# A mixture-of-experts stage cut into pairs of blocks and single blocks, with rows loaded already split and transposed

**Profiler page.** One profiled execution on the slowest core, in us unless ns is written; L12 is line 12 of the kernel. 1 busy time (PEld: TensorE's weight loads), 2 busy tenths in 40 slices (PEclk: granted clock), 3 DMA queues, 4 the chain that ended last, 5 costly groups with the idle time before them and its releaser, 6 DMA issues.

```text
span 478.9 us, 9857 instructions
## 1 busy us (share of the span) xinstructions
PE 411.0 (86%) x2876; PEld 317.9 (66%) x2877; DVE 319.3 (67%) x895; ACT 198.8 (42%) x339; POOL 142.2 (30%) x133
## 2 busy tenths in 40 slices
PE   3989899779898654039999999999999999999991
PEld 1345547436465543028888888888888888888880
DVE  2104755876769575917777777777777777777771
ACT  0214956775667464203443343333333434343330
POOL 8200300304253446800333222222223333222222
PEclk9999999999989975559999999999999999999997
DMA  7930037227534715240233332222222233332211
GB/s 241 327 117 0 22 117 247 90 88 237 203 121 130 258 65 167 78 144 1 46 50 67 53 53 44 46 44 44 44 44 44 44 49 62 56 54 44 44 22 23
DMA packets 32482, 43.46 MB, mean 91 GB/s; under 512 B 3088, under 2 KB 27920, under 8 KB 32336
## 3 DMA queue, kind: packets, MB, share of 16 engines
q1 hardware_dynamic: 19840, 27.24, 19.5%
q0 software_dynamic: 8880, 12.69, 13.8%
q10 hardware_dynamic: 3744, 3.31, 2.0%
HBM read 28.45 MB, written 14.78 MB: 90 GB/s over the span
## 4 chain that ended last, share of the span: by engine, by line
PE 73%; DVE 11%; ACT 4%; issue 4%; DMA 4%; POOL 2%; SPq 1%; POOLq 1%; DVEq 0%; ACTq 0%
PE o_ps L653 25%; PE s_ps L633 12%; PE t_ps L633 12%; PE proj L473 5%; PE s_ps L507 4%; PE o_ps L526 4%; PE proj L621 3%; PE proj L465 3%; DVE w2l L953 2%; PE proj L494 2%; POOL rows L404 2%; DMA xt<-rows 2%; PE proj L481 2%; PE t_ps L517 1%; DMA w2l<-ctxT 1%
## 5 line engine op out<-in xcount | busy, mean ns | idle before, releaser
L436 POOL DMA_INDIRECT out<-y,idx x46 | 72.5, 1576 | 196.7 <-DVE y L1189 189.7
L826 ACT ACTIVATE g<-s_ps,b_sb,down 128x256 f32<-128x256 f32 x92 | 46.9, 560 | 157.1 <-PE s_ps L633 157.1
L653 PE MATMUL o_ps<-w2h,gl 128*128 x368 | 100.3, 273 | 0.0
L653 PE MATMUL o_ps<-w2h,gh 128*128 x368 | 100.3, 273 | 0.0
L653 PE MATMUL o_ps<-w2l,gh 128*128 x368 | 100.3, 273 | 0.0
L1157 DVE TENSOR_SCALAR gh<-g,up 128x512 f16<-128x512 f32 x92 | 44.8, 486 | 40.9 <-ACT g L826 40.1
L1159 DVE SCALAR_TENSOR_TENSOR gl<-g,up,gh 128x512 f16<-128x512 f32 x92 | 69.1, 751 | 3.3
L826 ACT ACTIVATE g<-t_ps,b_sb,down 128x256 f32<-128x256 f32 x92 | 46.9, 559 | 13.5 <-PE t_ps L633 13.5
L404 POOL DMA_INDIRECT rows<-send,place x32 | 39.1, 1222 | 34.2 <-DVE place L1010 25.6
L653 PEld LDWEIGHTS o_ps<-w2l,gh 128*128 128x128 f16 x368 | 36.0, 98 | 4.2
L653 PEld LDWEIGHTS o_ps<-w2h,gl 128*128 128x128 f16 x368 | 36.0, 98 | 4.2
(11 more groups left out here) (160 smaller groups left out, 681.8 us busy)
## 6 DMA issues: line engine op xcount, KB each, us to landing
staged<-W1T SPq DMA_DIRECT2D x8, 1024.0 KB
staged<-W2T SPq DMA_DIRECT2D x8, 1024.0 KB
xt<-rows SPq DMA_DIRECT2D x23, 260.0 KB, 2.7
rows<-send POOLq DMA_DIRECT2D x8, 260.0 KB, 8.2
out<-x_sb ACTq DMA_DIRECT2D x4, 512.0 KB
w2l<-ctxT SPq DMA_DIRECT2D x4, 256.0 KB
x_sb<-x SPq DMA_DIRECT2D x2, 512.0 KB, 10.6
x_sb<-x ACTq DMA_DIRECT2D x2, 512.0 KB, 5.3
```

What stands on the lines that cost most here:

```text
L436: pool.indirect_dma_start(out=out, out_offset=bass.IndirectOffsetOnAxis(ap=idx[:, u, r:r + 1], axis=0), in_=y2[:, u, r, :], in_offset=None ...
L653: i = nc.tensor.matmul(y_ps[r][:, 0:D], l[:, m, r * P:(r + 1) * P], w[:, bass.ds(e, 1), m * D:(m + 1) * D].rearrange("p a n -> p (a n)"), ...
L826: i = nc.scalar.activation(g[:, m, :], h_ps[s][:, (m % MQ) * TR:(m % MQ + 1) * TR], ACT.Gelu, bias=b1_sb[:, bass.ds(e, 1), m:m + 1].rearra ...
```

**Old kernel.**

- time, median of 3: 478.15 us
- span of the profiled execution: 478.9 us
- TensorE busy: 411.0 us (86%)
- TensorE weight loads: 317.9 us (66%)
- VectorE busy: 319.3 us (67%)
- ScalarE busy: 198.8 us (42%)
- GpSimd busy: 142.2 us (30%)
- TensorE busy in 190 to 226 us: 15.56 us, mean granted clock 0.62
- TensorE busy in 250 to 462 us: 211.80 of 212 us, granted clock 1.00

**Reference program.**

```python
def _L0_xattn_ref(image_features, text_features, Wq, bq, Wk, bk, Wv, bv):
    query = jnp.einsum('bqi,ih->bqh', image_features, Wq) + bq
    key = jnp.einsum('bkt,th->bkh', text_features, Wk) + bk
    value = jnp.einsum('bkt,th->bkh', text_features, Wv) + bv
    scores = jnp.einsum('bqh,bkh->bqk', query, key) * scale
    weights = jax.nn.softmax(scores, axis=-1)
    return jnp.einsum('bqk,bkh->bqh', weights, value)

def _L0_ffn_ref(x, Wr, W1, b1, W2, b2):
    B, S, H, M, E, K = (4, 512, 256, 1024, 8, 2)
    logits = jnp.einsum('bsh,eh->bse', x, Wr)
    probs = jax.nn.softmax(logits, axis=-1)
    top_v, top_i = jax.lax.top_k(probs, K)
    top_v = top_v / jnp.sum(top_v, axis=-1, keepdims=True)
    out = jnp.zeros_like(x)
    for e in range(E):
        w_e = jnp.sum(jnp.where(top_i == e, top_v, 0.0), axis=-1)
        h = jnp.einsum('bsh,mh->bsm', x, W1[e]) + b1[e]
        h = jax.nn.gelu(h, approximate=False)
        y = jnp.einsum('bsm,hm->bsh', h, W2[e]) + b2[e]
        out = out + y * w_e[..., None]
    return out

x = x + _L0_xattn_ref(_layernorm(x, axis=-1), ctx_768, Wq, bq, Wk, bk, Wv, bv)
x = x + _L0_ffn_ref(_layernorm(x, axis=-1), Wr, W1, b1, W2, b2)
```

**Patch.** Rows are stored in the table as a float16 high and a float16 low part (split once by GpSimd) and loaded with a transposing DMA, so TensorE transposes and VectorE's split of the tile's input are gone. The loads of a row's gates and token number are separate. The tiles are cut into 5 early pairs, whose expert and rows are known from the first three batches, 11 late pairs, and 7 single blocks of 128 rows (two to a tile, the last alone): 39 blocks where there were 46. The last batch's transposes, logits and ranks run between the first tiles, and its rows are sent after the second tile's scatter. The order on TensorE is: first product of tile t+1, then second product of tile t, with two buffers of the gelu's halves. The second gate comes from a power on GpSimd in place of an exponential on ScalarE. The loops over tiles are unrolled.

```diff
+EARLY = -(-(2 * (B - 1) * LQ - E * (TR - 1)) // TR)
+BLOCKS = (2 * N - EARLY * TR + E * (P - 1)) // P
+SINGLES = E - 1
+PAIRS = (BLOCKS - SINGLES) // 2
+LATE = PAIRS + SINGLES
+SLOTS = EARLY + LATE
...
+def expert_tiles():
+    pairs = [(s,) for s in range(EARLY + PAIRS)]
+    singles = list(range(EARLY + PAIRS, SLOTS))
+    return pairs + [tuple(singles[k:k + 2]) for k in range(0, SINGLES, 2)]
...
+            def load_rows(t):
+                if t >= XB:
+                    sp.wait_ge(h_full, QUARTERS * (t - XB + 1))
+                if t >= MB:
+                    sp.wait_ge(added, 16 * BEFORE[t - MB + 1])
+                wide = TR if is_pair(t) else P
+                for r, slot in enumerate(TILES[t]):
+                    first = sp.value_load(row_of[0:1, slot:slot + 1], min_val=0, max_val=E * REGION - wide)
+                    sp.dma_start_transpose(xT[:, t % XB, :, r * P:r * P + wide],
+                                           rows[bass.ds(first, wide), 0:D].bitcast(F16)).then_inc(xt_in[t % XB], 16)
+                    sp.dma_start(xm[:, t % MB, r:r + wide // P, :],
+                                 rows[bass.ds(first, wide), D:ROW].rearrange("(h p) d -> p h d", p=P)).then_inc(meta_in[t % MB], 16)
+
             sp.wait_ge(tables_ready, 1)
+            sp.wait_ge(pads_set, 16 * E)
+            sp.wait_ge(sent[0], 16 * QT * 4)
+            sp.wait_ge(sent[1], 16 * QT * 2)
+            load_rows(0)
+            load_rows(1)
...
+            def split_rows(b):
+                pool.wait_ge(xn2_ready, b + 1)
...
+                nc.gpsimd.tensor_copy(high, xn2[:]).then_inc(row_split, 1)
+                pool.wait_ge(row_split, 2 * b + 1)
+                nc.gpsimd.tensor_tensor(low, xn2[:], high, ALU.subtract).then_inc(row_split, 1)
+
+            def second_over_first(b):
+                pool.wait_ge(gap_ready, b + 1)
+                nc.gpsimd.tensor_tensor(ratio[:], euler[:], gap[:], ALU.pow).then_inc(ratio_ready, 1)
...
+            scatter(0)
+            second_over_first(B - 1)
+            scatter(1)
+            send_rows(B - 1, 0)
+            send_rows(B - 1, 1)
...
+            def hidden(t, experts):
+                pe.wait_ge(xt_in[t % XB], rows_in(t))
+                wide = TR if is_pair(t) else P
                 for m in range(MC):
+                    if t and m % MQ == 0:
+                        pe.wait_ge(g_ready, (t - 1) * QUARTERS + (m // MQ + 1))
+                    for r, e in enumerate(experts):
+                        k = 0
+                        for w, x_at in ((w1h, 0), (w1h, DC), (w1l, 0)):
+                            for c in range(DC):
+                                at = c * M + m * P
+                                to = (m % MQ) * TR + r * P
+                                i = nc.tensor.matmul(h_ps[m // MQ][:, to:to + wide],
+                                                     w[:, bass.ds(e, 1), at:at + P].rearrange("p a n -> p (a n)"),
+                                                     xT[:, t % XB, x_at + c, r * P:r * P + wide],
+                                                     start=(k == 0), stop=(k == 3 * DC - 1))
...
+            hidden(0, now)
+            turn_normal(B - 1)
+            logits(B - 1)
+            for t in range(NTILES):
+                then = None
+                if t + 1 < NTILES:
+                    if t + 1 == EARLY:
+                        pe.wait_ge(tables_ready, 2)
+                    then = experts_of(t + 1)
+                    hidden(t + 1, then)
+                if t == 0:
+                    ranks(B - 1)
+                second(t, now)
+                now = then
```

On VectorE the last part of the attention stage becomes:

```diff
             aggregate(1, B - 1, stats2_ready, ln2_var)
+            early_table()
             scale(UNITS - 3)
-            ln2_apply(B - 1)
             low(UNITS - 4)
             scale(UNITS - 2)
-            route_logits(B - 1)
-            route_first(B - 1)
-            route_second(B - 1)
-            route_gates(B - 1)
-            route_places(B - 1)
             low(UNITS - 3)
+            scale(UNITS - 1)
             low(UNITS - 2)
-            scale(UNITS - 1)
...
             low(UNITS - 1)
...
+            ln2_apply(B - 1)
+            now = splits(0)
             dve.wait_ge(b2_in, 16)
+            route_logits(B - 1)
+            route_first(B - 1)
+            route_second(B - 1)
+            for t in range(NTILES):
+                then = splits(t + 1) if t + 1 < NTILES else None
+                results(t, now)
+                now = then
+                if t == 0:
+                    route_gates(B - 1)
+                    route_places(B - 1)
+                if t == 1:
+                    late_table()
```

More of the change, by code:

```diff
@@ L15 @@
+import math
 from contextlib import ExitStack
@@ L32 @@
 EPS = 1e-5
+LEAST = -3e38
 SCALE = float(D) ** -0.5
@@ L123, in build @@
         nextrow = sb("nextrow", [P, B + 1, E])
[L124 to L127, removed]
+        expert_of = sb("expert_of", [P, SLOTS], I32)
+        row_of = sb("row_of", [P, SLOTS], I32)
+        rank_of = sb("rank_of", [P, SLOTS])
+        again = sb("again", [P, SLOTS])
+        have, whole, units, pairs = (sb(name, [P, E], I32) for name in ("have", "whole", "units", "pairs"))
@@ new lines, in build @@
+        send = [sb(f"send{k}", [P, QT, ROW]) for k in range(2)]
+        stats = sb("stats", [P, 2, NT, 6])
+        mv = sb("mv", [P, 2, NT, 2])
+        vare = sb("vare", [P, 2, NT])
+        rstd = sb("rstd", [P, 2, NT])
+        lg = sb("lg", [P, QT, E])
+        less_top, first_at, first_one, others, second_at, second_one, next_at = (
+            sb(name, [P, QT, E]) for name in
+            ("less_top", "first_at", "first_one", "others", "second_at", "second_one", "next_at"))
+        place_of = sb("place_of", [P, 2, QT, E])
@@ L129, in build @@
+        top, gap, ratio, first8, second8, exp_sum, exp_inv = (
+            sb(name, [P, QT]) for name in ("top", "gap", "ratio", "first8", "second8", "exp_sum", "exp_inv"))
+        place_sum = sb("place_sum", [P, 2, QT])
+        chosen = sb("chosen", [P, QT, E], BF16)
+        place = sb("place", [P, B, 2, QT], I32)
+        xm = sb("xm", [P, MB, 2, META])
+        gates = sb("gates", [P, 4, 2])
         attn = ExitStack()
@@ L259, in build @@
         added = sem("added")
[L260 to L263, removed]
+        xt_in = [sem(f"xt_in{i}") for i in range(XB)]
+        meta_in = [sem(f"meta_in{i}") for i in range(MB)]
         h_full = sem("h_full")
@@ L330, in _ @@
+            for t in range(EARLY, NTILES):
+                load_rows(t)
+            sp.wait_ge(spare_set, 16)
             sp.wait_ge(stored, 16 * B)
[L331 to L350, removed]
+            sp.wait_ge(added, 16 * BEFORE[NTILES])
         @block.gpsimd
@@ L637, in hidden, with second @@
                     if m % MQ == MQ - 1:
                         i.then_inc(h_full, 1)
-            def second(t, e):
+            def second(t, experts):
                 for chunks in (range(0, MC - MQ), range(MC - MQ, MC)):
-                    for r in range(2):
-                        if chunks[0] == 0 and (not isinstance(t, int) or t):
-                            pe.wait_ge(y_ready, t * 2 + (r - 1))
+                    for r in range(halves(t)):
+                        e = experts[0] if is_pair(t) else experts[r]
+                        if chunks[0] == 0 and t:
+                            pe.wait_ge(y_ready, BEFORE[t - 1] + r + 1)
@@ L657, in second, with experts_of @@
                             i.then_inc(y_full, 1)
-            def tile(t, nxt):
-                e = pe.value_load(expert_of[0:1, bass.ds(t, 1)], min_val=0, max_val=E - 1)
-                hidden(t, e)
-                if nxt is not None:
-                    turn_tile(t + 1, nxt)
-                second(t, e)
-            turn_tile(0, 0)
-            pe.wait_ge(low_ready, UNITS)
-            tile(0, 1)
-            tile(1, 0)
-            with pe.Fori(2, TILES - 2, 2) as t:
-                for k in range(2):
-                    tile(t + k, (k + 1) % 2)
-            tile(TILES - 1, None)
+            def experts_of(t):
+                return [pe.value_load(expert_of[0:1, s:s + 1], min_val=0, max_val=E - 1) for s in TILES[t]]
+            pe.wait_ge(tables_ready, 1)
+            now = experts_of(0)
+            pe.wait_ge(low_ready, UNITS)
+            hidden(0, now)
[12 more added lines that the diff above has]
+                now = then
         @block.scalar
@@ L1098, in per_tile @@
-            def per_tile(a):
-                return a.unsqueeze(2).to_broadcast([P, TILES, E])
-            def per_expert(a):
-                return a.unsqueeze(1).to_broadcast([P, TILES, E])
-            count, tiles, last, first = (by_expert[:, k, :] for k in range(4))
-            ended, mine, less_tile, first_tile, offset, start, region = (by_tile[:, k, :] for k in range(7))
-            product, belongs = tile_expert[:, 0], tile_expert[:, 1]
```

(61 more changed lines are left out.)

426 lines of the change are left out of this document (222 added, 204 removed).

**Outcome.** Run time went down by 7.5%.

The kernel now takes 442.98 us (median of 4 runs, 442.17 to 444.46 us), where the kernel before, measured beside it, took 478.41 us (478.12 to 479.55 us). The ratio is 0.925, with a 95% interval of 0.922 to 0.928. In the later measurements the runs of one kernel, the kernel before included, fall in two groups some 5 us apart (478.1 to 481.8 and 483.8 to 485.1 us), so medians there carry that much noise. I therefore also give, for each profiled run, the time from the first expert product to the end, which leaves the attention stage out: by itself, that stage reached the last batch's statistics anywhere between 173.6 and 181.7 us in the profiles. The span of a profile of the kernel after is 1.9 us shorter than the time of that run (441.1 against 443.05 us).

The account below looks back on a forecast made before the run. TensorE was taken to bound the kernel from first to last expert tile. Start 195, pairs 168, single blocks 42, cold product 2.7, transposes and logits 6, waits 2, tail 11.3: 427 us; with GpSimd's 1 us, 428 us (416 to 450).

Parts of the forecast that it names:

- Fewer rows: Expert stage: 23 tiles of two blocks become 16 pairs and 7 single blocks, 168 us and 42 us.
- 16 pairs make 168 us: Expert stage on TensorE: without transposes a pair costs 10.5 us, so 16 make 168 us.
- seven single blocks 42 us: Expert stage on TensorE: each block of 128 rows costs 6.0 us, so seven take 42 us.
- the size I took, 3.4 us a block: First product of a single block, 48 half-wide matmuls: 3.4 us, between 2.6 us and 4.7 us if weight loads do not overlap.
- No transposes, no split on the way: Steady tile on TensorE: some 11.1 us with four transposes of 0.44 us; without them a pair costs 10.5 us.
- the way to the other side: Expert stage: transposing loads of 256 KB take 14 us or more a pair and set the pace, about 485 us; slower: 0.06.
- The earlier start: Before the first tile: it waits only for the last weight split, which can end near 195 us instead of 202.9 us.
- The 1 us that was added for GpSimd's splitting and power: Before the expert stage: extra splitting on GpSimd and the wait for its power cost perhaps 1 us, making 428 us.
- What moved onto TensorE's path: First tiles: last batch's transposes and logits, 2.0 and 3.6 us, and the cold first product, 2.7 us, join the busy stretch.
- The end: After the last tile: a tail of 11.3 us, kept as in the kernel before.
- the forecast sum of 427 us: Whole kernel: 195 + 168 + 42 + 2.7 + 6 + 2 + 11.3 = 427 us, before 1 us for GpSimd.

**Why the prediction was right, and what it got too small.**

The forecast was 428 us (416 to 450 us), faster; the kernel took 442.98 us after 478.41 us. The main cause of the gain stands: TensorE sets the pace of the expert stage, and the change takes work off it and starts it sooner. From the first product of tile 5 on, through the pairs and into the single blocks, it is busy for 122.30 of 122.3 us, as it was for 211.80 of 212 us before. The largest part of the 35 us is the work of seven blocks of 128 rows that are no longer computed: with the single blocks run as whole tiles the kernel took 467.8 us, 24.8 us more. With the last batch routed first, as before, it took 450.7 us, 7.7 us more, and with four transposes put back into 17 tiles 447.82 us, 4.8 us more. Together that is 37 us, and 35 us when the slowest runs of each are left out. These medians carry a few us of noise, and the power, the unrolled loops and the order of the products on TensorE were not undone, but there is little left for them to explain. About 15 us were forecast too much.

- *Fewer rows.* The steps "16 pairs make 168 us" and "seven single blocks 42 us" stood for 46 blocks becoming 39. Pairs took 167.7 us. With the single blocks run as whole tiles the time from tile 5's first product to the end was 205.9 us instead of 182.0 us, so the cut is worth 24 us. A single block cost 6.6 us and not 6.0. On average its matmuls of 128 columns follow each other at 79 to 84 ns (96 in 7.6 to 8.0 us), where half of the 109 ns for 256 columns would be 55 ns; the size I took, 3.4 us a block, should have been 3.8 to 4.0 us, and the last block, with no product of a next tile beside it, waits for VectorE as well. The Trainium skill, page "TensorE: Matmul & The Clock Gate", section "Back-to-back issue gap", gives about 81 ns for a sustained stream of weight load and matmul at 128 columns; the average of this trace agrees, though the first 24 matmuls of the last block, right behind wide ones, took 1.39 us, 58 ns each. (The 109 ns are 5.24 us for 48 matmuls in the chain of the kernel before; the group of the page that the prediction names for them shows 273 ns for one matmul, which overlaps its neighbours.)
- *No transposes, no split on the way.* A tile went from 11.1 us to 10.48 us, as forecast. With four transposes put back the period among the pairs was 10.92 us, so each of those tiles does pay their 0.44 us.
- *The transposing load.* That it could set the pace, with 14 us a pair, was the way to the other side (its terms, 195, 224 and 49 us, make 479 us with the end of 11.3 us, and not 485). It landed in a median of 3.2 us, beside a median of 2.7 us for the plain loads before, under a period of 10.48 us. The Trainium skill, page "Advanced Engine Details and Errata", section "X-Bar Transpose (TRN2)", says that such loads are as fast as regular ones; here they took half a microsecond longer to land, which costs nothing at this period.
- *The earlier start.* 195 us was forecast and 196.85 us measured. It is set by the last weight unit: with 3.3 us of table work moved out of its way the first product started at 193.33 us. The 1 us that was added for GpSimd's splitting and power cannot be told from noise: VectorE had the last batch's statistics at 175.0 us instead of 173.6 us, and other profiles of the same code vary by more. What the early start is worth was mis-sized through the next term: with the last batch routed first the first product started 21.0 us later (2.1 us of it from the attention stage's own variation), but the way from there to the end was 13.2 us shorter.
- *What moved onto TensorE's path.* This term was 10.7 us in the forecast (transposes and logits 6, one first product at the lower clock 2.7, waits 2) and 15.05 us in the profile. Transposes and logits with their gap took 4.7 us, less than forecast. VectorE cost 3.4 us of waiting instead of 2. I had asked of it only its mean load of a tile, 7 us of 10.5, which is right for the kernel after (77 of 115 us) though not for the kernel before, where the prediction states it (163 of 212 us, 8.5 us of a tile of 11.1 us). But in two tiles it also has the last batch's gates and places, a wait of 4.5 us for a power that GpSimd computes only behind a scatter, and 7 us of table. With the power put ahead of that scatter alone, this wait of 3.4 us was gone. With the table halved instead it was mostly gone too, but nothing was won (444.67 us), because the rows that hang on the table came 3.9 us too late. The largest miss is the clock: three products were 2.2, 2.8 and 1.8 us longer than 5.24 us, 6.8 us where 2.7 us had been forecast. This part is partly chance. In another profile, with the same code up to there, the three were 1.5, 0 and 1.5 us longer, and the stretch was 58.0 us instead of 62.2 us: there the whole term would have been 10.8 us, as forecast.
- *The end.* I kept the 11.3 us of before; it took 15.2 us. The scatters of single blocks are serial, 4.5 us each. With the single blocks moved to the middle the time from VectorE's last result to the end went from 14.0 to 9.75 us.

That the start, VectorE's wait and the end are separate terms is shown by undoing them together: with the single blocks in the middle, the power first, the early table later and the last rows sent earlier, the span of the profiled execution was 426.9 us (its time 428.87 us, the median 433.89 us). That this is near the forecast sum of 427 us is no support for the forecast, since it is another kernel. With wide matmuls ahead of the first product and later logits as well the span was 422.3 us (median 427.6 us, ratio 0.887, 0.880 to 0.894).

**What to carry to other kernels.**

Work that leaves an idle stretch for one that is saturated is paid at its full price, with the clock it can cost and the burst it puts on a second engine: price the gap and what moves into the busy stretch as two terms (here 21.0 us won and 13.2 us given back in one pair of profiles, of which up to 4.3 us is the clock's own variation). Ask of the engine beside the bottleneck not its mean load but its load in the tiles that carry extra work, and whether it waits there for something queued behind unrelated work of a third engine. Put pieces with a serial end (scatters that must not overlap) where a busy engine hides them, and the pieces with a short end last. Before a difference between two profiles is put down to an edit, compare a stretch that the edit leaves alone.

**What the runs showed of the hardware.**

The granted clock can fall again after a short lull. In the kernel after, TensorE had reached the full 2.4 GHz within its first product; then came eight transposes, 1.4 us of waiting and sixteen narrow float32 matmuls, and the next product ran at half of that for its first 5.2 us (granted clock 0.50 in 208.9 to 214.1 us) and took 8.05 us instead of 5.24 us.

Whether and for how long it falls varies by itself. Behind the same transposes, wait and logits that product took 6.5 to 8.1 us in nine profiles and 5.24 us, at a granted clock of 1.00, in one. Behind the same wait of 3.4 us for VectorE the next product took 6.7 to 7.1 us in three profiles and 5.4 us in two others. The same code, from the first product of tile 0 to that of tile 5, took 62.2 us in one profile, 59.5 us in two and 58.0 us in a fourth, so a single profile does not resolve 4 us there.

The first product of the expert stage, behind a TensorE that had little to do, was steadier: 6.8 to 8.1 us in ten profiles, and 5.4 to 5.6 us in the three where 24 wide matmuls had been set before it.
